# Graph network with expert layers: the edge-sorting opening, the mask slots and the expert offsets rewritten

### What is the reference?

```python
edge_index = jnp.stack([src, dst])        # 100000 edges, dst sorted, src in 0..3124
x = x + L0_gnn(layernorm(x), src, dst, edge_weight, ...)   # x is 3125 x 256, f32
x = x + L0_ffn(layernorm(x), ...)                          # shared MLP + 4 experts, top 2
x = x + L1_gnn(layernorm(x), edge_index, ...)              # two GCN convolutions
x = x + L1_ffn(layernorm(x), ...)                          # 8 experts, top 2
# message passing, three times in all:
agg = segment_sum(w[:, None] * x[src], dst, num_segments=3125)
# expert layer of the end:
out = tokens
for e in range(8):
    h = gelu(tokens @ w1[e] + b1[e]); out = out + combine[:, e:e+1] * (h @ w2[e] + b2[e])
```

### What was edited?

- The opening loads `dst` first; `src` is loaded from ScalarE's queue beside it, the weights after, and `x` after `dst`.
- The minimum and maximum of each chunk are no longer turned into rows and compared there. VectorE compares each chunk's maximum with all window starts (`passed`), and TensorE counts them with a product against a column of ones.
- The gathers go by pieces of 256 pair columns, and each piece uses only the chunk rows that can reach it: 20 (piece, row) products a field, 4832 columns, where it was 7 rows of 1184 columns, 8288. `pick` is as narrow.
- The casts of the fields go to ScalarE, the three-way split of the weights to GpSimd, and the copies of the gathered lane and weights to ScalarE.
- Of the layer norm of `x`, the first 5 tiles stay in the opening; the other 20 come behind the mask loop.
- The mask loop has three slots of 16 pairs where it had two, and three slots of 8 pairs for the weighted masks where it had two. The number of turns is unchanged.
- In the expert layer offsets are read into registers four at a time, where it was 18 to 24 at a time; the rank product of the second group of tokens comes one part later. `replies_back` has one semaphore for each buffer.

```diff
...
-SLOTS = 4
 MASK_BATCHES = 2
 MASK_PAIRS = MASK_BATCHES * BATCH
 MASK_TWOS = MASK_BATCHES * TWOS
-MASK_SLOTS = SLOTS // MASK_BATCHES
-UNROLL = SLOTS
-BATCHES = -(-STEPS_P // (UNROLL * BATCH)) * UNROLL
+MASK_SLOTS, PART_SLOTS = 3, 3
+LEAD = MASK_SLOTS * MASK_PAIRS
+UNROLL = MASK_SLOTS * MASK_BATCHES
+BATCHES = -(-STEPS_P // MASK_PAIRS) * MASK_BATCHES
+TURNS, TURNS_LEFT = divmod(BATCHES // MASK_BATCHES, MASK_SLOTS)
 PPAD = BATCHES * BATCH
+PICK = 256
+PICKS = [slice(n, min(n + PICK, PPAD)) for n in range(0, PPAD, PICK)]
+CHUNKS_OF = [range(max(0, p.start - WINDOWS + 1) // P, min(CROWS - 1, (p.stop - 1) // P) + 1) for p in PICKS]
...
+        passed_at = WGROUPS * PPAD // 2
+        passed = early[:, passed_at:passed_at + CROWS * WINDOWS // 2].bitcast(BF16).rearrange("p (j w) -> p j w", j=CROWS)
...
+        def load_edges(eng, dst, src, pads, loaded):
...
         @block.sync
         def _(sp):
...
-            for dst, src in ((dst_i, a["dst"]), (src_i, a["src"]), (w_raw, a["edge_weight"])):
...
+            load_edges(sp, dst_i, a["dst"], 1, dst_loaded)
+            load_edges(sp, w_raw, a["edge_weight"], 3, edge_weights_loaded)
...
+            load_edges(act, src_i, a["src"], 2, src_loaded)
+            act.wait_ge(dst_loaded, 16 * 3)
+            act.dma_start(x_nodes[:, 0:TILES - 1, :], a["x"][0:(TILES - 1) * P, :].rearrange("(t p) f -> p t f", p=P)).then_inc(x_loaded, 16)
             act.wait_ge(x_pad_zero, 1)
-            act.dma_start(x_nodes[:, 0:TILES - 1, :], a["x"][0:(TILES - 1) * P, :].rearrange("(t p) f -> p t f", p=P)).then_inc(x_loaded, 16)
...
+            act.wait_ge(src_split, 1)
+            act.copy(lane_n, lo_i).then_inc(fields_cast, 1)
+            act.wait_ge(dst_split, 1)
+            act.copy(key_n[0], high_i).then_inc(fields_cast, 1)
+            act.wait_ge(dst_split, 2)
+            act.wait_ge(src_split, 2)
+            act.copy(key_n[1], low_i).then_inc(fields_cast, 1)
+            act.copy(key_n[2], hi_i).then_inc(fields_cast, 1)
+            def keep_weights(n, f):
+                act.wait_ge(gathered, f + 1)
+                act.copy(pair_weight[:, :, n, :], over_banks(4 * (f % 2)).rearrange("p (g n) -> p g n", n=BATCH)).then_inc(fields_kept, 1)
+            act.wait_ge(gathered, 1)
+            act.copy(pair_lane, over_banks(0)).then_inc(fields_kept, 1)
+            keep_weights(0, 1)
+            act.copy(lane_f, lo_i)
+            act.copy(hi_f, hi_i)
+            keep_weights(1, 4)
+            keep_weights(2, 5)
...
+            pool.wait_ge(edge_weights_loaded, 16 * 3)
+            pool.tensor_copy(w_n[0], w_raw).then_inc(weight_split, 1)
+            pool.wait_ge(weight_split, 1)
+            pool.tensor_tensor(w_left, w_raw, w_n[0], ALU.subtract).then_inc(pool_chain, 1)
+            pool.wait_ge(pool_chain, count(1))
+            pool.tensor_copy(w_n[1], w_left).then_inc(weight_split, 1)
+            pool.wait_ge(weight_split, 2)
+            pool.tensor_tensor(w_left, w_left, w_n[1], ALU.subtract).then_inc(pool_chain, 1)
+            pool.wait_ge(pool_chain, count(1))
+            pool.tensor_copy(w_n[2], w_left).then_inc(weight_split, 1)
...
+            pool.tensor_tensor(rstd[:, 0:SUPER], eps_var[:, 0:SUPER], neg_half[:, 0:SUPER], ALU.pow).then_inc(rstd_ready, 1)
             stage_end(pool, 1)
+            for n in range(1, UNITS):
+                pool.wait_ge(input_eps, n)
+                of_unit = slice(n * QUADS, (n + 1) * QUADS)
+                pool.tensor_tensor(rstd[:, of_unit], eps_var[:, of_unit], neg_half[:, of_unit], ALU.pow).then_inc(input_rstd, 1)
...
-            dve.wait_ge(edges_loaded, 16 * 9)
...
+            dve.wait_ge(dst_loaded, 16 * 3)
             dve.tensor_copy(dst_f, dst_i).then_inc(dve_chain, 1)
...
-            dve.wait_ge(dve_chain, count(2))
...
             dve.wait_ge(dve_chain, count(1))
...
             d3 = dst_f.rearrange("p (j e) -> p j e", e=P)
-            dve.tensor_reduce(chunk_min, d3, AX, ALU.min).then_inc(dve_chain, 1)
             dve.tensor_reduce(chunk_max, d3, AX, ALU.max).then_inc(dve_chain, 1)
-            dve.wait_ge(dve_chain, count(2))
-            dve.wait_ge(consts_ready, 19)
-            for n, col in enumerate([chunk_min[:, j:j + 1] for j in range(CROWS)] + [chunk_max[:, j:j + 1] for j in range(CROWS)]):
-                dve.tensor_scalar(diags[n], ident[:, :], col, None, ALU.mult).then_inc(minmax_diag, 1)
-            dve.wait_ge(minmax_rows, 1)
...
-            for j in range(WGROUPS):
-                dve.tensor_scalar(overlap, max_row, window_low[:, j:j + 1], None, ALU.is_lt).then_inc(dve_chain, 1)
-                dve.wait_ge(dve_chain, count(1))
-                dve.tensor_reduce(chunk_first[:, j:j + 1], overlap, AX, ALU.add).then_inc(dve_chain, 1)
-                dve.wait_ge(dve_chain, count(1))
-            dve.scalar_tensor_tensor(pair_first, window_low, 1.0 / WIN, chunk_first, ALU.mult, ALU.add).then_inc(dve_chain, 1)
+            dve.wait_ge(dve_chain, count(1))
+            dve.tensor_scalar_mul(chunk_top, chunk_max, 32.0).then_inc(dve_chain, 1)
+            dve.wait_ge(dve_chain, count(1))
+            dve.wait_ge(first_consts, 5)
+            for j in range(CROWS):
+                dve.tensor_scalar(passed[:, j, :], window_off, chunk_top[:, j:j + 1], None, ALU.is_gt).then_inc(passed_ready, 1)
+            dve.wait_ge(src_loaded, 16 * 3)
+            dve.tensor_single_scalar(lo_i, src_i, P - 1, op=ALU.bitwise_and).then_inc(src_split, 1)
+            dve.wait_ge(chunks_counted, 1)
+            dve.scalar_tensor_tensor(pair_first[0:WGROUP, :], window_low[0:WGROUP, :], 1.0 / WIN, chunk_first[0:WGROUP, :], ALU.mult, ALU.add).then_inc(dve_chain, 1)
             dve.wait_ge(dve_chain, count(1))
             for j in range(WGROUPS):
                 dve.tensor_scalar(reached[j][0:WGROUP, :], pair_iota[0:WGROUP, :], pair_first[0:WGROUP, j:j + 1], None, ALU.is_ge).then_inc(ahead_ready, 1)
...
-            dve.wait_ge(dve_chain, count(1))
...
-            dve.wait_ge(dve_chain, count(1))
...
             dve.wait_ge(pair_windows, 1)
-            dve.tensor_scalar_add(window_of, over_banks(4), -1.0).then_inc(dve_chain, 1)
-            dve.wait_ge(dve_chain, count(1))
-            dve.tensor_tensor(chunk_of, pair_iota, window_of, ALU.subtract).then_inc(dve_chain, 1)
+            dve.tensor_tensor(chunk_of, pair_iota, over_banks(4), ALU.subtract).then_inc(dve_chain, 1)
             dve.wait_ge(dve_chain, count(1))
             for j in range(CROWS):
-                dve.tensor_scalar(pick[:, j, :], chunk_of, chunk_id[:, j:j + 1], None, ALU.is_equal).then_inc(picks_ready, 1)
-            dve.wait_ge(x_loaded, 32)
-            for t in range(TILES):
-                dve.bn_stats(stats[:, t, :], x_nodes[:, t, :]).then_inc(dve_chain, 1)
...
-            for t in range(TILES):
...
-            dve.tensor_scalar_add(eps_var, moments[:, :, 1], EPS).then_inc(eps_added, 1)
-            def norm_input(tiles):
...
-                for t in tiles:
...
+                dve.tensor_scalar(pick[j], chunk_of[:, PICKS_OF[j]], chunk_id[:, j:j + 1], None, ALU.is_equal).then_inc(picks_ready, 1)
+            dve.tensor_scalar_add(window_of, over_banks(4), -1.0).then_inc(windows_taken, 1)
+            dve.tensor_scalar(high_i, dst_i, 0x7ff0, 5, ALU.bitwise_and, ALU.logical_shift_left).then_inc(dst_split, 1)
+            dve.tensor_scalar(low_i, dst_i, 15, 5, ALU.bitwise_and, ALU.logical_shift_left).then_inc(dst_split, 1)
+            dve.tensor_reduce(chunk_min[:, 0:CROWS], d3, AX, ALU.min).then_inc(chunk_ends, 1)
...
+            def moments_of(n, counted):
+                tiles = range(n * QUADS, (n + 1) * QUADS)
+                for t in tiles:
+                    dve.bn_stats(stats[:, t, :], x_nodes[:, t, :]).then_inc(dve_chain, 1)
+                dve.wait_ge(dve_chain, count(QUADS))
+                for t in tiles:
...
+                dve.wait_ge(dve_chain, count(QUADS))
+                of_unit = slice(tiles.start, tiles.stop)
+                dve.tensor_scalar_add(eps_var[:, of_unit], moments[:, of_unit, 1], EPS).then_inc(counted, 1)
+            def norm_input(n):
+                for t in range(n * QUADS, (n + 1) * QUADS):
+                    i = dve.tensor_scalar(act_a[:, t, :], x_nodes[:, t, :], moments[:, t, 0:1], rstd[:, t:t + 1], ALU.subtract, ALU.mult)
+                i.then_inc(input_normed, 1)
+            dve.wait_ge(dve_chain, count(6))
+            dve.wait_ge(x_loaded, 32)
+            moments_of(0, eps_added)
+            dve.wait_ge(gathered, 3)
+            dve.scalar_tensor_tensor(pair_dst, window_of, -32.0 * WIN, over_banks(0), ALU.mult, ALU.add).then_inc(gathered_taken, 1)
+            dve.wait_ge(gathered_taken, 1)
+            dve.wait_ge(gathered, 4)
+            dve.tensor_tensor(pair_key, pair_dst, over_banks(4), ALU.add).then_inc(gathered_taken, 1)
+            dve.wait_ge(rstd_ready, 1)
+            norm_input(0)
...
```

(142 more changed lines are left out.)

255 lines of the change are left out of this document (132 added, 123 removed).

### What does the profiler show before the change?

The page is one execution under the profiler, slowest core; times in us unless marked ns, Lnnn a source line. Parts: engine busy times, 40 slices in busy tenths (PEclk is TensorE's granted clock), DMA queues, the critical chain, the costliest instruction groups (busy, mean ns, idle before and its releaser), DMA issues.

```text
span 1961.6 us, 30604 instructions
## 1 busy us (share of the span) xinstructions
PE 1761.3 (90%) x10213; PEld 1385.9 (71%) x10214; DVE 925.5 (47%) x1526; ACT 563.0 (29%) x843; POOL 153.3 (8%) x165
## 2 busy tenths in 40 slices
PE   1589999888888899999999999999999999988991
PEld 1278888888786577777777777756667777776871
DVE  5999999999882111111042223422212233345343
ACT  0013567788894000000011111333300000014540
POOL 3000000000000100000000000000000000151354
PEclk8889999999999999999999999989999999999996
DMA  2050334445458644445433444100045443443554
GB/s 90 1 170 22 133 142 174 195 189 211 198 229 325 185 134 137 146 134 152 152 115 117 121 129 118 51 1 0 17 156 171 132 119 115 136 157 96 155 157 138
DMA packets 125903, 260.95 MB, mean 133 GB/s; under 512 B 14925, under 2 KB 67303, under 8 KB 125467
## 3 DMA queue, kind: packets, MB, share of 16 engines
q1 hardware_dynamic: 108154, 240.30, 36.1%
q0 software_dynamic: 5568, 12.82, 2.1%
q10 hardware_dynamic: 12128, 7.16, 1.3%
HBM read 160.44 MB, written 108.04 MB: 137 GB/s over the span
## 4 chain that ended last, share of the span: by engine, by line
issue 55%; PE 25%; DVE 9%; ACT 5%; ACTq 2%; DMA 2%; POOL 1%; DVEq 1%; SPq 0%; POOLq 0%
PE ps L1814 9%; DVE act_c L1246 3%; PE ps L1880 3%; PE ps L1815 3%; PE ps L2100 2%; PE ps L2084 2%; ACT wide L754 2%; ACT ps L702 2%; ACTq L799 2%; PE ps L1785 1%; PE ps L1897 1%; DMA act_c<-expert_replies,pair_tab 1%; PE ps L2092 1%; PE ps L2076 1%; DMA wide<-weight_matrix 1%
## 5 line engine op out<-in xcount | busy, mean ns | idle before, releaser
L1880 PE MATMUL ps<-wide 128*128 128x320 f32 (+1 forms) x2000 | 535.0, 428 | 0.0
L1814 PE MATMUL ps<-early,act_c 128*128 128x200 bf16 x3552 | 440.4, 253 | 59.4 <-DVE act_c L1246 28.5
L1880 PEld LDWEIGHTS ps<-wide 128*128 128x128 f32 x2000 | 379.2, 191 | 142.4 <-issue 2.2
L1814 PEld LDWEIGHTS ps<-early,act_c 128*128 128x128 bf16 x3552 | 328.0, 98 | 81.0 <-issue 79.1
L1815 PE MATMUL ps<-early,act_c 128*128 128x208 bf16 x1184 | 302.4, 255 | 0.0
L1880 PE MATMUL ps<-wide,act_a 128*128 128x320 f32 (+1 forms) x1000 | 266.9, 429 | 3.2 <-DMA wide<-weight_matrix 3.2
L1246 DVE TENSOR_TENSOR act_c<-act_c,pair_tab 128x3072 bf16<-128x3072 bf16 x148 | 256.6, 1752 | 26.5 <-PE ps L1815 25.9
L1880 PEld LDWEIGHTS ps<-wide,act_a 128*128 128x128 f32 x1000 | 191.5, 192 | 77.4 <-DMA wide<-weight_matrix 3.6
L754 ACT COPY wide<-ps 128x832 f32<-128x832 f32 x200 | 169.9, 849 | 105.9 <-PE ps L1815 104.6
L702 ACT ACTIVATE ps<-wide 128x832 f32 (+1 forms) x200 | 173.4, 868 | 35.0 <-ACT wide L754 33.6
L1350 DVE TENSOR_TENSOR wide<-ps,rows 128x1280 f32<-128x1280 f32 x10 | 14.9, 1492 | 331.8 <-PE ps L1897 331.8
(11 more groups left out here) (232 smaller groups left out, 1378.0 us busy)
## 6 DMA issues: line engine op xcount, KB each, us to landing
wide<-weight_matrix SPq DMA_DIRECT2D x90, 800.0 KB, 4.5
wide<-count_matrix SPq DMA_DIRECT2D x45, 800.0 KB, 4.5
weight_matrix<-wide SPq DMA_DIRECT2D x60, 480.0 KB, 2.5
count_matrix<-wide SPq DMA_DIRECT2D x60, 480.0 KB, 2.5
weight_matrix<-wide SPq DMA_DIRECT2D x20, 560.0 KB, 2.7
count_matrix<-wide SPq DMA_DIRECT2D x20, 560.0 KB, 2.7
expert_replies<-wide SPq DMA_DIRECT2D x63, 128.0 KB, 1.7
wide<-weight_matrix SPq DMA_DIRECT2D x20, 400.0 KB, 3.8
```

What stands on the lines that cost most here:

```text
L1814: nc.tensor.matmul(weights, hot_parts[:, slot % MASK_BATCHES, part, two, :, k], hot_key[:, mask_slot, mask_two, 0:WCOLS, k], start=False, ...
L1880: i = nc.tensor.matmul(ps[:, 2 * sub + h, 0:n], features[:, q * QUADS + t, h * P:(h + 1) * P], moving, start=q == 0 and t == 0, stop=q == ...
```

### What were the times without the change?

| what | value |
|---|---|
| time, median of 3 runs (lowest, highest) | 1964.78 us (1956.3, 1967.49) |
| the profiled execution: its own time, its span | 1963.4 us, 1961.6 us |
| PE matmul busy | 1761.3 us (90%) |
| DVE busy | 925.5 us (47%) |
| ACT busy | 563.0 us (29%) |
| POOL busy | 153.3 us (8%) |
| mean granted TensorE clock | 0.962 |
| DVE busy in 200 to 300 us (inside the mask loop) | 98.48 us of 100 |
| the same in 450 to 500 us; ACT busy there | 45.65 us of 50; 42.58 us |
| the same in 550 to 600 us; ACT busy there | 44.64 us of 50; 46.56 us |

### What was predicted before the run?

One chain of short operations sets the end before the loop; VectorE, working 98 of 100 us, bounds the loop. 1964.8 - 53 (opening: 58 less 5) - 9 (loop) - 1 (offsets) = about 1902 us; 1884 to 1920, 8 times in 10.

### What happened to the run time?

Change in run time: -3.1%.

| what | before | after |
|---|---|---|
| time, median (lowest, highest) | 1960.54 us (1951.64, 1967.49), 4 runs | 1900.43 us (1897.42, 1903.83), 4 runs |
| ratio, 95% interval | | 0.9687 [0.966, 0.9715] |
| profiled execution: its time, its span | 1963.4 us, 1961.6 us | 1901.91 us, 1900.2 us |
| VectorE's first operation | 17.42 us | 6.46 us |
| first mask of the loop | 99.93 us | 51.36 us |

The rows of the table from the first mask on are differences of start times in the two timelines. They add up to the 61.4 us between the spans: 48.6 in the opening, 6.2 in the loop, -0.3 in the passes, 6.9 in the expert layer.

A forecast was written before the change was run, and what follows sets the result against it.

The forecast's parts named there:

- An earlier start: Head of the opening: VectorE can start when the destinations alone have landed, at an estimated 6 to 7 us; 11 us saved.
- The count of chunks in place of the reductions and diagonals: Opening, 17.42 to 42.46 us: a cast, one reduction, seven narrow compares and a short count replace the old operations; 19 us saved.
- in some 6 us: Opening: time claimed for the cast, one reduction, seven narrow compares and short count that replace 17.42 to 42.46 us.
- From the four compares to the picks: Opening, 42.46 to 59.48 us: four compares (3.07 us) and chunk numbers stay, casts and splits leave the chain; 10 us saved.
- Narrower picks (the masks for gathering) and gathers: Opening: 8288 to 4832 columns a field takes picks from 5.31 to 3.1 us, gathers from 27.05 to 15.8; 13 us saved.
- The end of the opening: Behind the last gather: five norms and the tables go, as the statistics move behind the loop; 5 us saved.
- 5 us taken off for what goes wrong: Opening: 58 us of savings cut to 53 for late casts on ScalarE and GpSimd and a gather at half clock.
- The loop: Mask loop: the third slot takes part of the 25.9 us VectorE waited for TensorE; 9 us counted, as ScalarE is busy late.
- Offsets in fours: Expert layer: reading offsets four at a time removes one 5.4 us stall but adds short ones; 1 us saved.
- some fifteen short ones: Expert layer: the short stalls expected from reading offsets four at a time, set against the removed 5.4 us; 1 us left saved.
- The rival in which each short read drains the pipeline: Expert layer: 17 added loads on TensorE cost 46 us; with 15 us for late norms, 1963 us; within 0.5% had 0.03.

### Why was the prediction right?

The main cause is the shorter opening. The first mask of the loop came at 51.36 us in place of 99.93, which is 48.6 of the 61.4 us between the two spans, and nothing downstream gave it back: the stretch behind the loop, three message passes with their dense layers, took 1146.4 us before and 1146.7 us after. The prediction was 1902 us; measured were 1900.43 us. The forecast took 62.8 us off a median of 1964.8 us; the two medians of the measurement, 1960.54 and 1900.43 us, are 60.1 us apart. The test kernels named below all have one more register operation at some waits of the mask loop; their times are therefore set against 1907.86 us, that of the one among them that otherwise only loads x first. The terms of the prediction, one by one:

- **An earlier start, 11 us.** Measured 11.0 us (6.46 against 17.42 us), and shown to count in full: with the loads put back alone, VectorE started at 17.54 us, the first mask came 11.1 us later and the kernel took 10.3 us longer (1918.19 against 1907.86 us). What makes the start early is that VectorE waits for the destinations alone; the 3.2 MB of x do not matter, since with x loaded first VectorE still started at 6.88 us.
- **The count of chunks in place of the reductions and diagonals, 19 us.** Measured 14.8 us (17.42 to 42.46 us against 6.46 to 16.67 us). The step "in some 6 us" was 10.2 us: the seven narrow compares took 7.29 us, because GpSimd split the weights beside them. With GpSimd idle in that stretch, in a kernel that loads x first and so has the weights later, they took 2.46 us. The prediction asked only whether the casts moved to GpSimd would come too late; they came early enough, and cost VectorE's time instead.
- **From the four compares to the picks, 10 us.** Measured 7.8 us (17.0 against 9.2 us). Here the four compares, counted at an unchanged 3.07 us, took 6.39 us. In a kernel changed only in that GpSimd makes its later constants behind the picks they took 3.08 us, so this miss is shown to have the same cause, with other work: constants that the kernel before made too, but had ready at 16.14 us, before VectorE began. The earlier start brought the two engines together, and the prediction did not ask what GpSimd does meanwhile.
- **Narrower picks (the masks for gathering) and gathers, 13 us.** Measured 9.8 us, from the start of the picks to the end of the last copy (33.8 against 24.1 us). The gathers fell from 27.05 to 17.2 us, not 15.8, and the picks rose from 5.31 to 6.50 us instead of falling to 3.1; with GpSimd's later constants behind them they took 3.51 us. That kernel's picks were ready 6.1 us sooner, but its first mask came only 2.0 us sooner, since the constants then held up what comes behind the picks. Putting the gathers alone back to 8288 columns moved the first mask by 7.6 us and the time by 8.2 us. Part of the 27.05 us was clock: the granted clock was 0.77 from 65 to 75 us before, and 1.00 from 26 to 50 us after.
- **The end of the opening, 5 us.** Measured 5.2 us (from the last copy to the first mask 6.6 against 1.4 us). The 20 norms moved behind the loop took no time there: VectorE began them at 554.5 us, and no product of the first pass had to wait for them.
- **5 us taken off for what goes wrong.** The terms above came to 58 us and brought 48.6, so 9.4 us went wrong. The three groups of compares (the seven, the four and the picks) took 4.8, 3.3 and 3.0 us more than with GpSimd idle or held back. The 5 us had been taken off for two other things. Of casts on ScalarE that come late some 2 us show: with the gathers at their old number of columns the first two groups took 2.2 us longer and the third began only 0.25 us later. A gather at half clock does not show: the granted clock was 1.00 from 16 to 50 us.
- **The loop, 9 us.** Measured 6.2 us. Going back to two slots alone cost about 5 us in the loop and 4.9 us in the time, so the slots are the cause of most of it. VectorE still waits 17.3 us for TensorE, which in turn waits 21.4 us for ScalarE to clear banks (15.7 before): this is what the prediction took its 9 us in place of 25.9 for.
- **Offsets in fours, 1 us.** This term was mis-sized most: measured 6.9 us in the expert layer, and 6.1 us when the long reads alone were put back (163.9 against 157.7 us; all kernels that read in fours took 156.7 to 157.9). The prediction counted only the longest single stall, 5.4 us, set most of it off against "some fifteen short ones", and left out the same reads on VectorE's side of a chain in which TensorE, VectorE and ScalarE hand each part to one another. It also left out the clock: behind the 5.4 us stall TensorE worked some 4 us at a granted clock of 0.50, both before and with the long reads put back, where it was 1.00 with fours; that is an estimated 2 us, half of that time. How much of the 6.9 us is TensorE's and how much VectorE's was not separated. The rival in which each short read drains the pipeline, for 46 us in all, did not come about; the code issues most of them one part ahead.

So the sum of 63 us came out as 61.4 because 6 us too few for the offsets made up for 4 us too many in the opening and 3 too many in the loop. The large steps were right in kind: the earlier start, the shorter chain, the narrower gathers and the third slots all gave time. That GpSimd would hold up VectorE was missing, and that the total came out within 2 us is luck.

That GpSimd slows VectorE is a thing that the Trainium skill has, in SBUF — State Buffer, section "SBUF: two separate sides": the two share a pair of SBUF ports, and of a VectorE operation in a two-port mode and a GpSimd operation the one that starts first holds the pair for the whole instruction while the other waits. By that rule, the trace agrees: in the changed kernel's opening, 17 of the 18 compares and picks ended a fixed time after the end of one GpSimd instruction that was at work when they began (two of these instructions began up to 0.03 us behind the compare): 0.22 us with 400 columns, 0.63 with 1184, 0.41 with 768, 0.36 with 672. The first of the four compares, for one, began at 16.67 us and took 2876 ns, until 19.54 us; the iota (index numbers that GpSimd writes) beside it ran from 16.18 to 18.91 us. The compares of 1184 columns took between 977 and 2876 ns there, and 830 to 836 ns before the change, with GpSimd idle.

Not settled: why the products of the gathers ran at a granted clock of 0.79 when GpSimd was held back, which took 1.7 us of that kernel's gain. Nor was the replacement of the reductions and diagonals undone alone; its 14.8 us stand on the two timelines.

### What carries over to other kernels?

In this case work moved off the busy engine still cost it time, because the helper was GpSimd and the busy engine ran short compares on SBUF: price the moved work at both ends, and place it where VectorE waits anyway. The same goes for work that is not moved: when a chain starts earlier, look at what the other engines do at its new time, as with the constants here. A chain of small operations ahead of a barrier is worth pricing piece by piece: 11.1 us of a later start at its head came out as 10.3 us of time. What is saved in its middle need not come out whole: with GpSimd held back the picks were ready 6.1 us sooner and the loop began 2.0 us sooner. When reads of many registers stand in a pipeline of several engines, read a few at a time and one part ahead; judge them by the length of the whole stretch and not by the longest stall.

### What did the runs show of the hardware?

In five test kernels whose mask loop differed from the changed kernel's only in one more register operation (an AND that leaves the value as it is) on each of some 200 waits of ScalarE and some 300 of TensorE, the loop took 8 to 10 us longer (514.3 to 515.9 us against 505.9), although neither engine is busy throughout; in the one with x loaded first, TensorE's wait for ScalarE in the loop went from 21.4 to 29.0 us and its idle time with no releaser in the profile (issue) from 21.6 to 29.1 us. Which of the two engines' operations costs it was not separated.

Stretches of dense layers with the same work took different times in different runs. The chains of waits of the changed kernel, 1190 to 1400 us, and then of the test kernel that reads the offsets at once, in the same two places, show it as long pieces of issue, that is, time in which the engine waited for nothing that the profile shows (start, length):

```profile
1213.61 36.59 issue
...
1347.50 37.38 issue
```

```profile
1223.27 30.48 issue
...
1351.05 29.36 issue
```

In the changed kernel the granted clock was 0.63 and 0.69 in the two slices from 1220 to 1240 us, and 1.00 from 1220 to 1250 us in the other; TensorE had been busy 9 to 10 of every 10 us ahead of it. From 1224 to 1236 us it was 0.50, the lower of its two levels (1.2 and 2.4 GHz), and from 1236 to 1238 us 0.95 again. In the second piece it was 0.50 from 1365 to 1375 us, and 1.00 in the other. That is 6 to 8 us a time, as much as two of the terms above, and it is why the parts were judged by the length of their own stretch and not by the total alone.
